# End of the experts on one engine: VectorE adds the gathered results to X, takes the statistics and writes the normed rows

### What is the reference?

```python
x = _layernorm(x + _L1_ffn_ref(x, ...), axis=-1)      # the last of six sublayers; x is returned

def _layernorm(x, axis=-1, eps=1e-05):
    m = jnp.mean(x, axis=axis, keepdims=True)
    v = jnp.var(x, axis=axis, keepdims=True)
    return (x - m) / jnp.sqrt(v + eps)

def _L1_ffn_ref(x, router_w, rms_w, w1, w2, rms_w_s, w1_s, w2_s):
    ...
    def _ffn(xn, rw, W1, W2):
        ms = jnp.mean(xn * xn, axis=-1, keepdims=True)
        h = xn * jax.lax.rsqrt(ms + RMS_EPS) * rw
        return jax.nn.silu(h @ W1) @ W2
    ...
    gates = jax.nn.softmax(xf @ router_w, axis=-1)
    top_v, top_i = jax.lax.top_k(gates, TOP_K)          # 2 of 14 experts for each row
    masked = jnp.zeros_like(gates).at[jnp.arange(N)[:, None], top_i].set(top_v)
    masked = masked / (masked.sum(axis=-1, keepdims=True) + EPS)
    routed = jax.vmap(lambda rw_, W1_, W2_: _ffn(xf, rw_, W1_, W2_))(rms_w, w1, w2)
    routed_out = jnp.einsum('end,ne->nd', routed, masked)
    shared = jax.vmap(lambda rw_, W1_, W2_: _ffn(xf, rw_, W1_, W2_))(rms_w_s, w1_s, w2_s).sum(0)
    return (routed_out + shared).reshape(B, T, D)
```

### What does the change do?

DVE now does all arithmetic of the ends but the roots. It adds the two gathered tiles of a group to X in place (two operations on 128x512, both operands in SBUF), takes the statistics from X, adds epsilon, and, after Pool's root, writes the four normed tiles in place with a subtraction and a multiplication. Pool keeps one operation of four for each group. PE and ACT have no part left. The order on DVE is new: sums of groups 0 to 5 are taken between the last additions of the shared expert, the writes of groups 0 to 3 stand ahead of the sum of group 6, and the writes of 4 and 5 ahead of the sum of group 7. Pool's order is as before: roots 0 to 3 in front of the last eight gathers, roots 4 to 7 behind them.

```diff
@@ stage_experts
-        shift = sb("shift", [P, GROUPS, GT])
-        minus_mean = sb("minus_mean", [P, GROUPS, GT])
+        stats = sb("stats", [P, GT, 6])
+        scrap = sb("scrap", [P, 1])
+        moments = sb("moments", [P, GROUPS, GT, 2])
+        var_eps = sb("var_eps", [P, GROUPS, GT])
...
-        p_sum = (b[4], b[0], b[1], b[2], b[5], b[6], b[7], b[3])
-
-        tail = NormTail(nc, GT, lambda n, shape: sb(n, shape), lambda n: Signal(nc, "ex_" + n, 1))
...
@@
             pool.wait_ge(ready, 3)
             for h in range(2):
                 nc.gpsimd.memset(resets[h][:, :, 0:1], 0.0).then_inc(ready, 1)
-            credit(pool, tail.floored)
             def root(q):
                 pool.wait_ge(meaned, q + 1)
                 s = slice(8 * q, 8 * q + 8)
                 nc.gpsimd.tensor_tensor(rnorm[:, s], mean_sq[:, s], W["minus_half"][:, 0:8], ALU.pow).then_inc(rooted, 1)
 
             def finish(g):
-                pool.wait_ge(tail.aggregated.sem, tail.aggregated.now(g, 1))
-                nc.gpsimd.tensor_tensor(minus_mean[:, g, :], W["zeros"][:, 0:GT], tail.moments[:, :, 0], ALU.subtract)\
-                    .then_inc(negated, 1)
-                nc.gpsimd.tensor_tensor(tail.var_eps[:, :], tail.moments[:, :, 1], W["ln_eps"][:, 0:GT], ALU.add)\
-                    .then_inc(tail.floored.sem, 1)
-                pool.wait_ge(tail.floored.sem, tail.floored.now(g, 1))
-                nc.gpsimd.tensor_tensor(rstd[:, g, :], tail.var_eps[:, :], W["minus_half"][:, 0:GT], ALU.pow)\
-                    .then_inc(tail.rooted.sem, 1)
-                pool.wait_ge(tail.rooted.sem, g + 1)
-                pool.wait_ge(negated, g + 1)
-                nc.gpsimd.tensor_tensor(shift[:, g, :], minus_mean[:, g, :], rstd[:, g, :], ALU.mult)\
-                    .then_inc(shift_ready, 1)
+                pool.wait_ge(floored, g + 1)
+                nc.gpsimd.tensor_tensor(rstd[:, g, :], var_eps[:, g, :], W["minus_half"][:, 0:GT], ALU.pow).then_inc(sum_rooted, 1)
 
             root(0)
             root(1)
@@
                     last = pe.matmul(p_y[k % 2][:, 0:D], hidden[:, k % AHEAD, c * P:(c + 1) * P], w2_now[:, k % AHEAD, c, :],
                                      start=(c == 0), stop=(c == HC - 1))
                 last.then_inc(y_done, 1)
-
-            def begin_sum(g):
-                pe.matmul(p_sum[g][:, :], W["ident"], group(g), start=True, stop=False)
-
-            def sum_up(g):
-                pe.wait_ge(back_landed[g], 16 * 2 * GT)
-                pe.matmul(p_sum[g][:, :], W["ident"], back[:, g * GT:(g + 1) * GT, 0, :], start=False, stop=False)
-                pe.matmul(p_sum[g][:, :], W["ident"], back[:, g * GT:(g + 1) * GT, 1, :], start=False, stop=True)\
-                    .then_inc(summed, 1)
 
             turn_raw()
             route()
@@
                 if g + 1 < GROUPS:
                     shared_up(g + 1)
                 shared_down(g)
-            pe.wait_ge(added, GROUPS)
-            for g in range(GROUPS):
-                begin_sum(g)
-            for g in range(GROUPS):
-                sum_up(g)
 
         @block.scalar
         def _(act):
@@
                     silu(k + 2)
             for g in range(FIRST, GROUPS):
                 shared_silu(g)
-            for g in range(GROUPS):
-                act.wait_ge(shift_ready, g + 1)
-                for j in range(GT):
-                    last = nc.scalar.activation(X[:, g * GT + j, :], p_sum[g][:, j * D:(j + 1) * D], ACT.Identity,
-                                                bias=shift[:, g, j:j + 1], scale=rstd[:, g, j:j + 1])
-                last.then_inc(written, 1)
 
         @block.vector
         def _(dve):
-            credit(dve, tail.counted, tail.aggregated)
             tt, reduce = nc.vector.tensor_tensor, nc.vector.tensor_reduce
             steps = [0]
 
@@
                     dve.wait_ge(h_done, k - AHEAD + 1)
                 nc.vector.tensor_copy(x_t[:, k % AHEAD, :], p_x[k % 2][:, 0:P]).then_inc(x_ready, 1)
 
+            def sum_up(g):
+                dve.wait_ge(added, g + 1)
+                dve.wait_ge(back_landed[g], 16 * 2 * GT)
+                for c in range(2):
+                    tt(group(g), group(g), back[:, g * GT:(g + 1) * GT, c, :], ALU.add).then_inc(summed, 1)
+                    dve.wait_ge(summed, 2 * g + c + 1)
+                if g:
+                    dve.wait_ge(aggregated, g)
+                for j in range(GT):
+                    last = nc.vector.bn_stats(stats[:, j, :], X[:, g * GT + j, :])
+                last.then_inc(counted_stats, 1)
+                dve.wait_ge(counted_stats, g + 1)
+                nc.vector.memset(scrap[:, :], 0.0)
+                for j in range(GT):
+                    last = nc.vector.bn_aggr(moments[:, g, j, :], stats[:, j, :])
+                last.then_inc(aggregated, 1)
+                dve.wait_ge(aggregated, g + 1)
+                nc.vector.tensor_scalar(var_eps[:, g, :], moments[:, g, :, 1], LN_EPS, None, ALU.add).then_inc(floored, 1)
+
+            def write(g):
+                dve.wait_ge(sum_rooted, g + 1)
+                for j in range(GT):
+                    last = nc.vector.tensor_scalar(X[:, g * GT + j, :].unsqueeze(1), X[:, g * GT + j, :].unsqueeze(1),
+                                                   moments[:, g, j, 0:1], rstd[:, g, j:j + 1], ALU.subtract, ALU.mult)
+                last.then_inc(written, 1)
+
             dve.wait_ge(landed["experts"], 48)
             for e in range(SHARED):
                 last = nc.vector.tensor_scalar(shared_w1[:, e, :], w1[:, ROUTED + e, :], rms_w[:, ROUTED + e:ROUTED + e + 1], None,
@@
                     x_copy(k + 3)
                 if k + 4 < SLOT_TILES:
                     weights(k + 4)
-            for g in range(FIRST, GROUPS):
-                add_shared(g)
             for g in range(GROUPS):
-                dve.wait_ge(summed, g + 1)
-                dve.wait_ge(tail.aggregated.sem, tail.aggregated.before(g, 1))
-                for j in range(GT):
-                    last = nc.vector.bn_stats(tail.stats[:, j, :], p_sum[g][:, j * D:(j + 1) * D])
-                last.then_inc(tail.counted.sem, 1)
-                dve.wait_ge(tail.counted.sem, tail.counted.now(g, 1))
-                dve.wait_ge(tail.floored.sem, tail.floored.before(g, 1))
-                nc.vector.memset(tail.scrap[:, :], 0.0)
-                for j in range(GT):
-                    last = nc.vector.bn_aggr(tail.moments[:, j, :], tail.stats[:, j, :])
-                last.then_inc(tail.aggregated.sem, 1)
+                if g >= 2 and FIRST + g - 2 < GROUPS:
+                    add_shared(FIRST + g - 2)
+                if g == 6:
+                    for done in range(4):
+                        write(done)
+                if g == 7:
+                    write(4)
+                    write(5)
+                sum_up(g)
+            write(6)
+            write(7)
 
 
 def weight_layout():
```

More of the change, by code:

```diff
@@ L2490, in stage_experts @@
         picked, gated = sem("picked"), sem("gated")
-        summed, negated, shift_ready, written = sem("summed"), sem("negated"), sem("shift_ready"), sem("written")
+        summed, written, sum_rooted = sem("summed"), sem("written"), sem("sum_rooted")
+        counted_stats, aggregated, floored = sem("counted_stats"), sem("aggregated"), sem("floored")
         stored = sem("stored")
```

### What did one profiled run look like?

How to read it: one execution, slowest core, us unless ns; L and a number is a source line. 1 busy time by engine, 2 the same in 40 slices (tenths; PEclk the granted TensorE clock), 3 DMA queues, 4 the chain that set the end, 5 groups by cost and what they waited for, 6 DMA issues and landing times. The chain is left out here.

```text
span 1328.1 us, 30994 instructions
## 1 busy us (share of the span) xinstructions
PE 1153.8 (87%) x10168; PEld 824.6 (62%) x10168; DVE 865.7 (65%) x2309; ACT 855.3 (64%) x1942; POOL 560.4 (42%) x778
## 2 busy tenths in 40 slices
PE   2788899998899999999999899996788766899993
PEld 1456567776555555555555577775677754699851
DVE  3688578888566666666665477786788846477612
ACT  2776476665677777777776566663778747566613
POOL 2333354444222222322222244553556635773675
PEclk9899999999999999999999999997999976999996
DMA  9900000000000000000000000000000000265612
GB/s 311 165 1 1 9 14 12 16 12 2 1 0 0 0 0 0 0 0 0 0 0 0 6 1 0 0 1 9 13 17 14 13 1 21 65 163 149 159 48 80
DMA packets 60631, 43.25 MB, mean 33 GB/s; under 512 B 5888, under 2 KB 56320, under 8 KB 60416
## 3 DMA queue, kind: packets, MB, share of 16 engines
q1 hardware_dynamic: 56160, 32.84, 10.6%
q0 software_dynamic: 4096, 8.43, 2.2%
q10 hardware_dynamic: 288, 0.92, 0.2%
HBM read 24.00 MB, written 18.17 MB: 32 GB/s over the span
## 5 line engine op out<-in xcount | busy, mean ns | idle before, releaser
L1251 ACT ACTIVATE sm_hidden<-sm_p_h 128x1024 f32<-128x1024 f32 x128 | 124.2, 1023 | 105.5 <-PE sm_p_h L1344 103.9
L1354 PE MATMUL sm_p_g<-sm_hidden,sm_combine_t 128*64 128x512 f32 x512 | 124.1, 605 | 1.4 <-ACT sm_hidden L1251 1.4
L953 DVE TENSOR_REDUCE at_neg_max<-at_p_s 128x16 f32<-128x1024 f32 x64 | 78.3, 1224 | 51.7 <-PE at_p_s L797 51.7
L726 POOL TENSOR_TENSOR at_centred<-at_tail_total,at_tail_moments 128x256 f32<-128x256 f32 x32 | 19.6, 613 | 170.1 <-DVE at_tail_moments L112 170.1
L913 ACT ACTIVATE at_probs_t<-at_p_pt 128x512 f32<-128x512 f32 x128 | 69.5, 594 | 23.1 <-PE at_p_pt L808 22.4
L1157 POOL TENSOR_TENSOR sm_rnorm<-sm_floor_ssq,minus_half 128x1 f32<-128x1 f32 x32 | 17.6, 549 | 156.4 <-DVE sm_floor_ssq L1431 156.4
L2588 POOL DMA_INDIRECT ex_rows<-results,ex_place x64 | 64.4, 1006 | 42.1 <-issue 24.0
L959 DVE TENSOR_TENSOR at_shifted<-at_p_s,at_neg_max 128x1024 f32<-128x1024 f32 x64 | 78.1, 1221 | 3.8
L797 PE MATMUL at_p_s<-at_spread_k,at_spread_q 64*128 64x256 f32 x512 | 75.0, 413 | 1.1 <-POOL at_spread_k L709 1.1
L2576 POOL DMA_INDIRECT sorted_rows<-ex_rows,ex_place x64 | 63.5, 993 | 26.3 <-issue 18.8
L709 POOL TENSOR_TENSOR at_spread_k<-at_k_t,pack 128x1024 f32<-128x1024 f32 x32 | 60.6, 1894 | 27.2 <-ACT at_k_t L888 27.2
(11 more groups left out here) (343 smaller groups left out, 3407.1 us busy)
## 6 DMA issues: line engine op xcount, KB each, us to landing
sorted_rows<-zeros SPq DMA_DIRECT2D x2, 2902.5 KB, 33.8
ex_x_in<-sorted_rows SPq DMA_DIRECT2D x90, 64.5 KB
results<-ex_y_out SPq DMA_DIRECT2D x90, 64.0 KB
ew<-w SPq DMA_DIRECT2D x1, 2048.0 KB, 13.7
at_c_in<-ctx SPq DMA_DIRECT2D x16, 128.0 KB
cr_c_in<-ctx SPq DMA_DIRECT2D x16, 128.0 KB, 2.1
out<-X SPq DMA_DIRECT2D x8, 256.0 KB, 2.3
pack<-weights SPq DMA_DIRECT2D x1, 1875.5 KB, 10.9
```

The source lines that it names most:

```text
L953: nc.vector.tensor_reduce(neg_max[:, p, :], p_s[p][:, :, :, :, :].rearrange("p h b j k -> p (h b j) k"), AX_X, ALU.max, negate=True).then_ ...
L1251: nc.scalar.activation(hidden[:, c, :, :].rearrange("p b h -> p (b h)"), p_h[c % 2][:, :, :].rearrange("p b h -> p (b h)"), ACT.Gelu).then ...
L1354: last = pe.matmul(p_g[rows(b), :], combine_t[:, par, c, rows(b)], hidden[:, c, b, :], start=(c == 0), stop=(c == C - 1))
```

### How fast was the old version?

| | |
|---|---|
| median of 3 runs (lowest, highest) | 1325.96 us (1325.13, 1330.11) |
| the profiled execution: time, span | 1329.86 us, 1328.1 us |
| PE, DVE, ACT, Pool busy in the span | 87%, 65%, 64%, 42% |
| from 1300.2 us to 1312.0 us: PE, DVE, ACT, Pool busy | 0.94, 0.96, 1.06, 9.47 us of 11.80 |
| from 1312.0 us to 1321.0 us: PE, DVE, ACT, Pool busy | 3.78, 2.23, 6.01, 4.76 us of 9.00 |
| granted TensorE clock, 1293.0 to 1300.2, 1300.2 to 1312.0, 1312.0 to 1321.0 us | 1.00, 0.65, 0.50 |
| Pool's root of one group (L2557, 128x4) | 1016 ns, 8 times |
| DVE's four row statistics of one group (L2955), from PSUM, start to end | 0.89 us |
| DVE's four aggregations of one group (L2961), start to end | 0.38 us |
| store of the last group: issue, landing after issue | 1320.5 us, 2.3 us |

### What was expected?

Pool's serial gathers, then one serial end of group 7, were taken as the bound. 2.6 us between the gathers plus 1.2 us at group 7's end gave 3.8 us gained: 1322.2 us, range 1319.2 to 1324.8.

### What happened to the run time?

About level: a run takes 0.31% less time than it did.

The changed kernel took 1321.95 us (median of 7 executions, 1321.04 to 1323.72), the kernel before 1327.05 us beside it (7 executions, 1324.64 to 1330.11). The ratio is 0.9969 with a 95% interval of 0.9958 to 0.998: faster by 0.31%, or 2.7 to 5.6 us. The profiled execution took 1321.36 us, with a span of 1319.6 us.

What follows compares the result with a forecast made beforehand.

Steps and rivals of the forecast that it cites:

- The stretch between the gathers: Between Pool's gathers, at the ends of groups 0 to 3: only four roots remain, about 2.6 us gained.
- The gathers: Pool's 64 serial gathers: one issued every 1.30 us, an even cadence expected to hold beside DVE's work.
- the forecast's way to the slow side: DVE's new SBUF traffic slows Pool's gathers; 0.2 us on each of the last 30 gives about 1328 us.
- The end of group 7: Behind the last landing: DVE's waiting writes, adds, statistics, root and writes end near 1316.6 us for 1320.47.

### Why was the prediction right in its time, and where its reasons failed?

The change made the kernel 0.31% faster (interval 0.20% to 0.42%); forecast were 1322.2 us and a change within 0.5%, measured were 1321.95 us.

**The main cause.** Pool is the bottleneck of the last 60 us: it issues the gathers one by one, and the program can't end before Pool's closing drain, which ends 7.9 us behind Pool's last operation. The change shortened Pool's own time. Between the gathers, where the ends of groups 0 to 3 stand, Pool's stretch fell from 7.29 to 4.29 us. From the last gather's start to Pool's last operation it fell from 9.51 to 8.21 us. With Pool's three small operations put back for groups 0 to 3 alone, the stretch between the gathers was 7.29 us again and the distance from the second half's first gather to the end went from 62.75 back to 65.77 us, for 66.08 before the change.

**The stretch between the gathers** was forecast to shrink by 2.6 us and shrank by 3.00. The step was right and its size a little low: the four roots took 4.09 us together for the 4.3 it had allowed, and the gap behind the last was 0.18 us for 0.3. It credited the whole stretch to the fewer operations on Pool and did not say that this needs ready statistics. With Pool's part changed alone and the sums left on PE, the stretch was 5.86 us, since the roots waited 1.6 us for statistics that PE's sums delivered one every 1.72 us. So Pool's part alone gives 1.43 of the 3.00 us, and the other 1.57 needed the sums on VectorE, taken before the roots.

**The gathers** were taken to keep their step of 1.30 us. That missed: the starts of the first 24 of the second half spread over 30.47 us for 29.93, and the last eight over 9.34 for 9.19, together 0.69 us lost. Three of the 32 took 1.15 to 1.25 us instead of 1.00, and all three were issued while one of VectorE's new additions of two SBUF operands was running. The kernel with Pool's part alone, which has no such additions, had none slow and 29.91 and 9.19 us. This was the forecast's way to the slow side, at about a tenth of the 6 us it had priced. It had set it aside because the gathers kept an even step beside VectorE's copies of weights; those copies are short (mostly 0.28 to 0.35 us), and the step was not quite even: in the kernel before seven of the first 32 gathers, which ran beside them, took 1.03 to 1.11 us.

The Trainium skill says, in "SBUF — State Buffer", section "SBUF: two separate sides", that VectorE and GpSimd share a port pair, held for a whole instruction, and that a VectorE operation with two SBUF inputs takes it against a GpSimd operation that reads SBUF. By that rule a gather, which takes its row numbers from SBUF, waits for the rest of an addition that began before it. The traces agree: in the eight profiled kernels with these additions (0.67 to 0.69 us each), 38 gathers began 0.09 to 0.55 us behind the start of one, and every one of them ended 0.87 to 0.88 us behind its end, so that they took 1.01 to 1.46 us, the longer the earlier in the addition they began. Seven that began within 0.03 us of its start and five that began 0.65 us or more behind it took 1.00 us; beside those seven the addition took 0.73 to 0.75 us instead. So what is lost depends on where the gathers fall against the additions, and three of 32 fell badly here.

**The end of group 7** is the step that failed. The forecast followed the last group to its last write and store and counted the tail behind them as fixed. The last write did end 1.68 us earlier from the last gather's start (9.36 for 11.04 us), but the tail behind it is not fixed: it was 7.63 us before and 8.29 us after. The store's wait was over at 1313.8 us, 4.3 us before Pool's drain. With the last write alone made 1.81 us later, the distance from the last gather's start to the end stayed at 17.61 us (17.65 without); with Pool's last operation alone 1.87 us later it became 19.59. So ScalarE's slower writes of group 7, which the forecast counted, were not on the path, and what counts is when Pool's last operation for group 7 is done. That came 1.30 us earlier: the sum took PE 3.82 us before (1312.02 to 1315.84), and from the landing near 1304.5 us to the start of the statistics it is now 3.0 us, of which 1.4 are the additions and 1.6 the wait for the writes of groups 4 and 5; and Pool has only the root to do there. The forecast had seen that wait and put it at 1.9 us. With group 7 summed ahead of those two writes the kernel took 1320.33 us, and its end stood 1.50 us nearer to the last gather, though its last write ended 0.29 us later.

**Why the total fitted.** The forecast was 2.6 + 1.2 = 3.8 us earlier. The traces give 3.00 + 1.30 - 0.69 - 0.28 = 3.33 us; the 0.28 lie behind Pool's drain and are unexplained. The gathers' loss, put at nothing, was small. That the gain at the end came out near is luck: the forecast read 1.2 us from the last write, which in fact came 1.68 us earlier, while Pool's last operation, which counts, came 1.30 us earlier. In the kernel with group 7 summed first the two went opposite ways. The medians differ by 5.1 us, with an interval of 2.7 to 5.6 that holds 3.3 and 3.8 alike, so the time could not tell the forecast's account from the right one.

### What carries over to other kernels?

Before pricing the last stretch, read the closing instructions of every engine in the view of the line that closes the stage. The chain of waits can end at the last write, and the engine with the long drain still ends last; then only its own last operation counts. Where one engine issues serial work, take every small operation off it, and see that its inputs are ready when it comes to them: half of the 3.0 us gained between the gathers needed the earlier statistics too. And let the engines beside it do first what feeds it, and older results later: with group 7 summed ahead of the writes of groups 4 and 5 the end came 1.5 us nearer to the last gather.

### What did the runs show of the hardware?

- Pool's closing drain ended 7.9 us behind Pool's last operation in all ten profiled kernels, at the close of this stage, whose Pool issues indirect DMAs. At the close of the stage before (L2047), Pool's drain ended 0.1 us behind its last root. It goes with Pool's last operation and not with the last gather: that gather started 14.6 us ahead of the drain's end with group 7 summed first, and 17.4 us ahead in the kernel before. What it waits for was not tried.
- A gather that began 0.09 to 0.55 us into a VectorE addition of two SBUF operands (128x512, 0.69 us) ended 0.87 to 0.88 us behind that addition's end, 38 times of 38. Alone it takes 1.00 us; the worst took 1.46 us.
- Before, PE had been idle for 10.9 us when group 7 landed, and the granted clock was 0.50, the lower of its two levels (1.2 GHz), from 1312 to 1321 us: its sum of two gathered tiles took 3.82 us. VectorE's two additions take 1.41 us.
- Executions of the kernel before spread from 1320.25 to 1330.72 us. A difference of two spans is not a gain here; distances between events inside a trace repeat better: the stretch with four roots was 4.29 us in all seven kernels that have it, and their last eight gathers spread over 9.32 to 9.35 us.
